# Attention: the place of the output's transposes and projection in TensorE's order, moved in three of four groups

**Trace summary.** One profiled execution on the slowest core, in us unless ns is written; L12 is line 12 of the kernel. 1 busy time (PEld: TensorE's weight loads), 2 busy tenths in 40 slices (PEclk: granted clock), 3 DMA queues, 4 the chain that ended last, 5 costly groups with the idle time before them and its releaser, 6 DMA issues. The chain is left out here.

```text
span 1621.7 us, 38380 instructions
## 1 busy us (share of the span) xinstructions
PE 1397.3 (86%) x11898; PEld 939.7 (58%) x11898; DVE 1223.5 (75%) x2825; ACT 1160.4 (72%) x2631; POOL 863.3 (53%) x1140
## 2 busy tenths in 40 slices
PE   5999869999999999978991599999977707999998
PEld 2445434445445445434440499999933307999997
DVE  5777588888888888837866677777778585777776
ACT  5788527777777777767873488888746606888886
POOL 4688635445445445443435477777423106777772
PEclk9999859999999999999995699999979858999999
DMA  5022211111111111000116133222201131323332
GB/s 161 30 75 85 74 35 45 41 44 44 40 45 43 40 44 44 19 2 20 34 39 204 46 58 68 54 52 53 51 14 40 53 104 40 85 66 69 75 81 52
DMA packets 127646, 91.92 MB, mean 57 GB/s; under 512 B 18800, under 2 KB 121008, under 8 KB 127536
## 3 DMA queue, kind: packets, MB, share of 16 engines
q1 hardware_dynamic: 110128, 69.47, 15.0%
q0 software_dynamic: 17408, 20.99, 6.7%
HBM read 55.26 MB, written 35.13 MB: 56 GB/s over the span
## 5 line engine op out<-in xcount | busy, mean ns | idle before, releaser
L837 DVE TENSOR_REDUCE negmax<-s 128x2 f32<-128x1024 f32 (+3 forms) x384 | 389.3, 1044 | 55.3 <-PE s L822 47.6
L1051 ACT ACTIVATE at_p<-at_x_ps 128x512 f32<-128x512 f32 x640 | 355.3, 596 | 100.6 <-PE at_x_ps L935 96.1
L1374 POOL DMA_INDIRECT e_x_in<-xn,e_rows x256 | 269.3, 1052 | 171.7 <-issue 87.2
L1106 POOL TENSOR_SCALAR_AFFINE_SELECT at_p<-at_p 128x256 f32<-128x256 f32 (+1 forms) x448 | 190.4, 439 | 246.0 <-ACT at_p L1051 245.8
L1528 DVE TENSOR_TENSOR e_hid_lo<-e_hid,e_hid_hi 128x512 fp32r<-128x512 f32 x256 | 175.6, 691 | 86.0 <-ACT e_hid_hi L1481 84.8
L935 PE MATMUL at_x_ps<-qr,kr 50*128 50x512 bf16 (+3 forms) x1024 | 221.2, 304 | 20.3 <-ACT at_p L1051 11.3
L816 PE MATMUL s<-kr,qr 48*128 48x512 bf16 (+3 forms) x1024 | 176.8, 311 | 11.8 <-DVE negmax L837 7.2
L1480 ACT ACTIVATE e_hid<-e_h_ps 128x512 f32<-128x512 f32 x256 | 157.4, 615 | 32.0 <-PE e_h_ps L1420 31.8
L951 PE MATMUL at_o_ps<-at_p,at_va 128*32 128x512 f32 (+3 forms) x2048 | 178.1, 443 | 0.0
L1481 ACT ACTIVATE e_hid_hi<-e_h_ps 128x512 fp32r<-128x512 f32 x256 | 158.5, 619 | 0.0
L935 PEld LDWEIGHTS at_x_ps<-qr,kr 50*128 50x128 bf16 x1024 | 66.5, 94 | 157.0 <-ACT at_p L1051 143.4
(11 more groups left out here) (217 smaller groups left out, 3325.0 us busy)
## 6 DMA issues: line engine op xcount, KB each, us to landing
sums<-xres SPq DMA_DIRECT2D x32, 256.0 KB
xres<-sums SPq DMA_DIRECT2D x32, 256.0 KB, 2.9
qr<-q_parts SPq DMA_DIRECT2D x128, 48.0 KB
kr<-k_parts SPq DMA_DIRECT2D x128, 48.0 KB
xres<-in_x_dram SPq DMA_DIRECT2D x8, 512.0 KB, 8.3
qr<-q_parts SPq DMA_DIRECT2D x128, 32.0 KB
xn<-m_n_xhat SPq DMA_DIRECT2D x16, 256.0 KB, 2.3
e_x_in<-xn,e_rows POOLq DMA_INDIRECT x256, 2.7
```

Source lines behind the costliest of these rows:

```text
L837: self.nc.vector.tensor_reduce(out, scored, AX.X, ALU.max, negate=True).then_inc(self.s_read, 1)
L1051: a.activation(p_sb[g % 2][:, i, :], x_ps[i % 2][:], ACT.Exp, scale=SCALE).then_inc(x_read, 1)
L1106: sel = gp.affine_select(out=part, in_=part, compare_op=ALU.is_ge, fill=0.0, base=0, pattern=[[0, n] for n in part.shape[1:-1]] + [[1, P]] ...
L1374: nc.gpsimd.indirect_dma_start(out=x_in[k][u][:], out_offset=None, in_=xn_dram, in_offset=bass.IndirectOffsetOnAxis(ap=rows[:, at:at + 1], ...
```

**Starting point.**

- median of 3 runs: 1619.63 us (1617.95 to 1620.2)
- profiled execution, its span: 1621.7 us
- TensorE matmul busy: 1397.3 us (86%)
- VectorE busy: 1223.5 us (75%)
- ScalarE busy: 1160.4 us (72%)
- GpSimd busy: 863.3 us (53%)
- exponents, L1051: 640, 596 ns each

**Reference program.**

```
q, k, v = x @ Wq, x @ Wk, x @ Wv          # 16 heads, 4 kv heads, rotary on q and k
att = softmax(where(causal, q @ k.T * scale, min))
y = (att @ v) @ Wo
x = x + y
```

**Change tried.** The value products of chunks 2 and 3 stand behind tile 7. In groups 1, 2 and 3 the output's step is moved from behind tile 9 to behind these products; in group 0 it stays behind tile 9.

```diff
 WEIGH = {1: (0,), 4: (1,), 7: (2, 3)}
-ROWS_AT, OUTPUT_AT, MISC_AT, PARTS_AT = 4, 7, 9, 7
+ROWS_AT, OUTPUT_AT, PARTS_AT = 4, 7, 7
+MISC_AT = (9, 7, 7, 7)
...
                                 weigh(n - 1, 1 - u, NKV - 1, WEIGH[i])
-                            if i == MISC_AT and g == 3:
+                            if i == MISC_AT[g] and g == 3:
                                 turn_output(n, 0, use(n, g, False))
-                            elif i == MISC_AT and not is_first(n):
+                            elif i == MISC_AT[g] and not is_first(n):
                                 if g == 0:
                                     turn_output(n - 1, 1, use(n, g, False))
                                 elif g == 1:
```

**Effect.** The changed kernel takes 1650.12 us (median of 5 runs, 1648.94 to 1659.39) against 1619.63 us before (five runs with those made since, 1617.95 to 1623.73): 30.5 us more. The ratio is 1.02, 95% interval 1.0185 to 1.0215. The profiled execution has a span of 1657.7 us; it is the longest of the five, 9 us above the median.

The account below looks back on a forecast made before the run. TensorE was taken to bound attention; stalls of 0.53 to 0.67 us in each of 46 groups add 24 to 31 us with nothing given back, so 1647 us was predicted, range 1633 to 1657.

Parts of the forecast that it names:

- TensorE sets the pace, in program order: In attention, TensorE, busy 96.25 of 100 us against ScalarE's 79.57, loses time only if the new order makes it stand still.
- Tile 0 can start 1.08 us behind tile 8, a stall of 0.53 us: Between tile 8 and the next group's tile 0: a loop of 0.42 plus 0.66 us, with only 0.55 us of work left.
- Tile 1 then waits 0.14 us more for tile 9: At the next group's tile 1: tile 9 is read about 0.56 us later, TensorE has about 0.40 us of work.
- The length of the block drops out: Tile 8 is delayed by the whole moved block, so the projection costs the same as the transposes, 0.53 to 0.67 us.
- Nothing gives it back: No gain offsets the stalls: the 0.18 us stall further on comes from another tile pair; chance of faster 0.04.

**Why the prediction was right, and where its terms were off.**

**Main cause.** Each group of four heads has ten exponent tiles (0 to 9), and their products take turns in two buffers between TensorE and ScalarE. That forms a loop: a product, its exponent, and then the product that takes the same buffer. From tile 8 to the next group's tile 0 this takes 1.16 us, and TensorE has only 0.55 us of other work for it. Before, the output's step (transposes or projection, 0.59 to 1.09 us) filled the rest. Moved ahead of tile 8 it delays tile 8 by its whole length and leaves 0.61 us of the gap empty, in 46 groups. The batch grew from 30.39 to 32.31 us, 29.4 us over the layer, of 30.5 measured. With the value products of chunks 2 and 3 (0.79 us) put into the emptied gap, and the step left at its new place, the kernel took 1619.78 us against 1619.76 before: that shows that the empty gap is the cause, not the new place of the step. With exponents of half the width on the last two tiles the changed kernel took 1636.60 us, 13.5 less, so ScalarE's latency lies in the loop.

The Trainium skill, "Perfetto Trace Analysis", section "Optimization Strategy", says that the same gap repeating on the engine that should be saturated can mean too little SBUF or PSUM for the next tile. The trace agrees in part: the gap of 0.54 us repeats at each changed group and is a wait for a PSUM buffer, but the number of buffers is the same in both kernels, and the order of the work alone made it (1619.63 to 1650.12 us) and removed it (1619.78 us).

**Point by point.**

- *TensorE sets the pace, in program order.* Right. It was busy 96.25 of 100 us before and 91.24 after, at the same clock.
- *Tile 0 can start 1.08 us behind tile 8, a stall of 0.53 us.* Right in kind, too small in size: the way took 1.16 us, which less 0.55 us of work leaves 0.61. The term that was short is the time from an exponent's start to the product that waits for it, taken as 0.66 us from another tile pair; here it took 0.74 (467.83 to 468.57). The first part of the way, from product to exponent, was right at 0.42 us (467.41 to 467.83).
- *Tile 1 then waits 0.14 us more for tile 9.* This step failed. The sum itself is off: 0.56 less 0.40 is 0.16, and the two exponents start 0.49 us apart (457.12 and 457.62 before) and not 0.56. More than that, behind the transposes nothing was added: from tile 0 to tile 1 it took 0.41 us, against 0.40 before. The 0.40 us had been read as work, but only 0.29 us of it was: with exponents of half the width on tiles 8 and 9 in the kernel before, tile 1 followed after 0.29 us and the kernel took 1613.09 us, 6.7 less. The other 0.11 us were there already; only behind the projection, where the distance had been 0.29 us and became 0.40, did the change add them. That they are a wait for tile 9 is not shown: in the changed kernel with the short exponents tile 1 still came 0.40 us behind tile 0, though both exponents had ended 0.27 us before. The two errors nearly cancel, which is luck: 0.67 us at most was priced, 0.64 a group measured.
- *The length of the block drops out.* Right in the main. With the projection alone moved (1.09 us long) a batch grew by 0.74 us, not by 1.09. But it does not cost the same as the transposes: with all three moved the batch grew by 1.92 us, which leaves 0.59 for each of the other two, and the difference is the 0.11 us of tile 1 with the rounding.
- *Nothing gives it back.* Right. The stall of 0.18 us at tile 4 is still there: from 300 to 700 us it stands 28 times in the kernel before and 34 times in the changed one (at 463.32 for one).
- *What was not foreseen: the clock in the last batch.* There TensorE has no maxima scores left to form. In the kernel before, its granted clock was 1.00 up to the last exponent and fell only behind it (0.64 from 720 to 728 us). With the projection alone moved it fell to 0.50 within the last batch and the kernel took 1638.41 us, 8 more than its batches explain. With the step behind tile 8, one tile later than in the changed kernel, it fell to 0.50 too and the kernel took 1665.64 us; with the last batch alone put back in the old order it took 1649.59. About 10 of these 16 us go with the lower clock; 4.6 us lie ahead of the attention, where both kernels do the same work. In the changed kernel it fell in the profiled execution (0.60 and 0.50 from 728 to 744 us), which at 1659.39 us is 9 above the median; the other four took 1648.94 to 1652.74 at a mean clock of 0.932 or more, against 0.925. So it is at most a small part of the 30.5 us, of which the batches explain 29.4. Why it falls in every run of one order, as their times have it, and in one of five of another was not settled.

**What to carry to other kernels.**

Before moving a block on an engine that works in order, measure two things at the place that it leaves: the loop through the buffer (product, reader, next product in the same buffer) and the work left to cover it. The block is free only where it covers; moved out, it cost here about its length or the uncovered rest of the loop, whichever was smaller (0.59 us for the transposes, 0.74 for the projection of 1.09), unless something else of that size took its place. And a distance between two instructions is not work until one knows that nothing delayed it: 0.40 us between two products held 0.11 us of delay, and the idle column showed none.

**What the runs showed of the hardware.**

- The granted clock of TensorE fell from 1.00 (2.4 GHz) to 0.50 (1.2 GHz) though no wait of its matmuls in the eight microseconds before it was longer than 0.68 us. TensorE's timeline with the step behind tile 8, in the last batch; the same value burst takes 0.86 us and then 1.51 us:

```profile
728.38 0.39 PE L936 MATMUL at_x_ps<-qr,kr 50*128 50x384 bf16 x2 [0.68 <-ACT at_p L1052]
728.70 0.86 PE L952 MATMUL at_o_ps<-at_p,at_va 128*32 128x256 f32 x16
...
736.05 0.60 PE L936 MATMUL at_x_ps<-qr,kr 50*128 50x384 bf16 x2 [0.68 <-ACT at_p L1052]
736.58 1.51 PE L952 MATMUL at_o_ps<-at_p,at_va 128*32 128x256 f32 x16
```

  The Trainium skill, "TensorE: Matmul & The Clock Gate", section "What's actually happening", puts it so: "the default state is throttled, and activity releases the throttle". The traces agree with two levels of the clock, 1.00 and 0.50, but busy time alone does not sort them here: ahead of the fall above TensorE was busy 6.00 of 8 us; with the last batch in the old order the clock was 0.79 in a window with 6.63 us busy and 1.00 in one with 6.20. In the kernel before it was 1.00 with 5.71 us busy and 0.64 in the next window:

```profile
712.00:720.00 8.00, 5.71 (x74) 2.48 (x66) 4.11 (x24) 3.55 (x7) 3.06 (x7) 1.00 0.01 2
720.00:728.00 8.00, 5.25 (x22) 3.82 (x23) 5.30 (x28) 1.79 (x3) 3.66 (x4) 0.64 0.00 1
```

- A few stalls in one batch cost more through the clock than by themselves: with the step behind tile 8 in the last batch too, 2 us of stalls and about 10 us of clock, read from the two traces.
